# An earlier request for one weight tile, and unread products on TensorE in two waits, in an eight-core state-space block

## The edit

SyncE asks for tile 7 (`G - 1`) right after the store of the cumulative rows, ahead of the wait for that store. Tiles 8 to 11 are asked for after the first broadcast, ahead of the second. TensorE runs three 128 x 512 products of the mask into a bank that nobody reads, once the constants are there and before its first real product, and two more after the last output product, before it waits for x1.

```diff
         sp.wait_ge(scan_done, NCH)
         sp.dma_start(cum_dram, cumT[:, OWN:S]).then_inc(st_cum, 16)
+        load_w(G - 1)
         sp.wait_ge(st_cum, 16)
         sp.wait_ge(x_lo_done, KD)
         load_cum(0)
+        for m in range(G, G + RAW + 1):
+            load_w(m)
         sp.wait_ge(ln_done, 1)
         sp.wait_ge(ratio_done, 1)
         sp.wait_ge(pos_done, 1)
         load_cum(1)
-        for m in range(G - 1, G + RAW + 1):
-            load_w(m)
         for j in range(WO):
             load_wo(j)
...
+        def unread(dst, n):
+            for _ in range(n):
+                nc.tensor.matmul(dst[:, :], mask[:, 0:P], mask[:, :], start=True, stop=True)
+
+        pe.wait_ge(const_done, 1)
+        unread(ps_gate, 3)
         pe.wait_ge(wdt_lo_done, 1)
...
             project_out(j)
 
+        pe.wait_ge(x_tok_done, PAIRS)
+        pe.wait_ge(skip_done, PAIRS)
+        unread(ps_tok, 2)
         pe.wait_ge(x1_done, 1)
```

## What the kernel has to compute

```python
proj = einsum('bsd,ed->bse', x, in_proj_w)
gate, hBC, dt = split(proj)                      # 8192, 8192 + 2*8*128, 128
hBC = silu(causal_conv1d(hBC, conv_w) + conv_b)  # -> hs, Bm, Cm
dt = clip(softplus(dt + dt_bias)); A_dt = dt * -exp(A_log)
A_cum = cumsum(A_dt)                             # inside each chunk
Y_diag = C . B . exp(segsum(A_dt)) . (hs * dt)   # own chunk
Y_off = C . (decayed states of earlier chunks) . exp(A_cum)
g = (Y_diag + Y_off + hs * D) * silu(gate)
out = groupwise_rmsnorm(g) * norm_w @ out_proj_w.T
x = layernorm(x + out)
W1, W2, W3 = (m + mean(|w - m|) * sign(w - m) for each w, m)
x = layernorm(x + (silu(x @ W1.T) * (x @ W3.T)) @ W2.T)
```

## Where the time went without the edit

| what | before |
|---|---|
| time, median of 3 runs | 508.31 us (507.13 to 508.89) |
| time of the profiled execution | 508.63 us |
| span of the profiled execution, core 1 | 506.9 us |
| spans of cores 0 to 7 | 500.6, 506.9, 501.2, 504.6, 499.4, 503.8, 504.2, 501.7 us |
| mean granted clock of cores 0 to 7 | 0.992, 0.982, 0.992, 0.989, 0.991, 0.989, 0.989, 0.989 |
| busy on core 1: PE, DVE, ACT, POOL | 94%, 68%, 63%, 57% |
| chain that ended last | PE 75%, issue 11%, DVE 7%, DMA 3% |
| median time to landing of a weight tile (w_raw) | 4.9 us |
| of a group's cumulative rows | 7.9 us |

### One profiled run, no edit

The page is one execution under the profiler, slowest core; times in us unless marked ns, Lnnn a source line. Parts: engine busy times, 40 slices in busy tenths (PEclk is TensorE's granted clock), DMA queues, the critical chain, the costliest instruction groups (busy, mean ns, idle before and its releaser), DMA issues.

```text
span 506.9 us, 6924 instructions; the slowest of 8 cores (499.4 to 506.9 us)
## 1 busy us (share of the span) xinstructions
PE 477.6 (94%) x2433; PEld 373.4 (74%) x2433; DVE 343.6 (68%) x539; ACT 320.4 (63%) x551; POOL 289.8 (57%) x178
## 2 busy tenths in 40 slices
PE   2999789999999999999999999999999999987995
PEld 1788668888887888888878888888788887743542
DVE  2588477679575847775775658575857766868841
ACT  3766585698779677956977696679677843220110
POOL 1574577759848676777578576948676653200000
PEclk9999797999999999999999999999999999998999
DMA  7527484536865884777399939885984532549000
GB/s 187 188 84 194 151 294 154 183 121 195 311 207 152 247 285 152 249 233 256 118 311 281 340 106 335 274 296 129 290 260 158 186 107 75 201 122 347 3 0 21
DMA packets 35890, 98.87 MB, mean 195 GB/s; under 512 B 3728, under 2 KB 10256, under 8 KB 34832
## 3 DMA queue, kind: packets, MB, share of 16 engines
q1 hardware_dynamic: 35856, 98.43, 59.9%
HBM read 98.08 MB, written 0.33 MB: 194 GB/s over the span
## 4 chain that ended last, share of the span: by engine, by line
PE 75%; issue 11%; DVE 7%; DMA 3%; ACT 2%; POOL 1%; SPq 0%; POOLq 0%; DVEq 0%; ACTq 0%
PE bank L61 15%; PE bank L63 15%; PE bank L62 15%; PE bank L970 10%; PE bank L943 8%; PE bank L909 5%; PE bank L947 5%; DVE conv L519 2%; DMA attn<-in_xT 2%; DMA attn<-cum_rows 1%; PE bank L959 1%; DVE attn L641 1%; PE bank L895 1%; DVE cT L519 1%; POOL w_lo L777 0%
## 5 line engine op out<-in xcount | busy, mean ns | idle before, releaser
L777 POOL TENSOR_TENSOR w_lo<-w_raw,w_hi 128x1024 fp32r<-128x1024 f32 x72 | 177.4, 2465 | 78.6 <-ACT w_hi L362 78.6
L61 PE MATMUL bank<-x_hi,w_hi 128*128 128x512 f32 (+1 forms) x324 | 133.6, 412 | 17.0 <-DVE x_lo L633 9.8
L519 DVE SCALAR_TENSOR_TENSOR conv<-bank,par,conv 128x511 f32<-128x511 f32 (+2 forms) x192 | 143.2, 746 | 4.9 <-ACT conv L367 0.4
L63 PE MATMUL bank<-x_hi,w_lo 128*128 128x512 f32 (+1 forms) x324 | 127.5, 393 | 0.0
L62 PE MATMUL bank<-x_lo,w_hi 128*128 128x512 f32 (+1 forms) x324 | 127.4, 393 | 0.0
L559 DVE TENSOR_TENSOR x_tok<-bank,w_tab 128x512 f32<-128x512 f32 x64 | 44.0, 688 | 93.0 <-PE bank L909 93.0
L367 ACT ACTIVATE conv<-bank,par 128x512 f32<-128x512 f32 x64 | 49.5, 774 | 87.5 <-PE bank L63 87.5
L61 PEld LDWEIGHTS bank<-x_hi,w_hi 128*128 128x128 f32 x324 | 63.6, 196 | 29.6 <-issue 9.9
L362 ACT ACTIVATE w_hi<-w_raw 128x1024 fp32r<-128x1024 f32 x72 | 75.4, 1047 | 3.6 <-DMA w_raw<-in_w_tiles 3.6
L943 PEld LDWEIGHTS bank<-x_tok,attn 128*128 128x128 f32 x384 | 52.7, 191 | 28.9 <-issue 26.6
L63 PEld LDWEIGHTS bank<-x_hi,w_lo 128*128 128x128 f32 x324 | 63.3, 195 | 13.4
(11 more groups left out here) (127 smaller groups left out, 610.7 us busy)
## 6 DMA issues: line engine op xcount, KB each, us to landing
w_raw<-in_w_tiles SPq DMA_DIRECT2D x72, 512.0 KB, 4.9
f_raw<-in_w_ffn SPq DMA_DIRECT2D x48, 448.0 KB, 5.1
wo_raw<-in_w_out SPq DMA_DIRECT2D x58, 256.0 KB, 5.5
attn<-cum_rows SPq DMA_DIRECT2D x8, 1024.0 KB, 7.9
w_early<-in_w_ffn SPq DMA_DIRECT2D x4, 896.0 KB, 7.7
attn<-in_w_ffn SPq DMA_DIRECT2D x4, 896.0 KB, 14.1
w_middle<-in_w_ffn SPq DMA_DIRECT2D x2, 896.0 KB, 6.7
x_tok<-in_w_ffn SPq DMA_DIRECT2D x2, 896.0 KB, 8.2
```

Source lines behind the costliest of these rows:

```text
L61: nc.tensor.matmul(dst, st_hi, mv_hi, start=first, stop=False)
L63: return nc.tensor.matmul(dst, st_lo, mv_hi, start=False, stop=last)
L519: return nc.vector.scalar_tensor_tensor(out=acc, in0=src[:, lo - d:lo - d + n], scalar=scale, in1=acc, op0=ALU.mult, op1=ALU.add)
L777: nc.gpsimd.tensor_tensor(w_lo[m % SPLIT][:, :], w_raw[m % RAW], w_hi[m % SPLIT][:, :].bitcast(F32), ALU.subtract).then_inc(w_lo_done, 1)
```

## On the chip

The kernel now needs 0.73% less time.

| | before | after |
|---|---|---|
| median of all executions | 508.09 us (14) | 506.09 us (14) |
| ratio of undisturbed executions, 95% interval | 1 | 0.9927 (0.9903 to 0.9951) |
| profiled execution | 508.63 us | 507.37 us |
| its slowest span | core 1, 506.9 us | core 3, 505.6 us |
| spans of cores 0 to 7 | 500.6, 506.9, 501.2, 504.6, 499.4, 503.8, 504.2, 501.7 | 498.9, 500.2, 505.5, 505.6, 497.9, 498.7, 498.8, 500.7 |

The kernel is 0.73% faster, about 3.7 us: 0.9927 of 508.09 is 504.4 us. Both medians include one execution of over 560 us; the ratio leaves that out, and two others after (507.29 and 507.62 us) with it. The other 13 executions after fall into two groups: seven from 501.1 to 504.9 us, and six from 507.3 to 507.9 us. In each of the six, two neighbouring cores (0 and 1, or 2 and 3) are mostly 5 to 8 us over the others, at a mean granted clock of at most 0.978.

What follows compares the result with a forecast made beforehand. The prediction took most of the kernel to be bound by TensorE, so early idle is paid in full. 508.3 us less 4.8 and 0.5 gave 503.0 us, range 500.5 to 506.0 us.

Steps and rivals of the forecast that it cites:

- Step 1: Core 1 near 53 us: requesting the tile first cuts TensorE's wait from 3.5 to 1.3 us; with clock, 4.8 us.
- Step 2: At the start: three unread products fill time before x arrives; idle of about 2.7 us stays, so nothing gained.
- Step 3: At the end, around the 2.7 us wait for x1: two unread products shorten the idle, counted as 0.5 us.
- The way to the other side: Clock falls move onto both remaining gaps, second broadcast collides with next tiles: gain lost, 510 us; slower given 0.03.

## Afterwards

### Why the total held while its terms did not

The forecast was 503.0 us from 508.3, with a range of 500.5 to 506.0; the comparison gives 504.4 us. The total fell in the range, but it was put together wrongly: one saving was booked too high, one at nothing and one far too low, and a loss in the tail was not foreseen. That these nearly cancel is luck.

**What caused the measured gain.** Three savings of similar size on each core, of which the two made by unread products are together the larger, less what a lower granted clock takes in the tail (the stretch from x1 to the end). Here a low pair is two neighbouring cores that both run the tail at a granted clock of 0.81. In executions with no low pair the kernel before took 508.2 and 508.4 us on two chips and the whole change 503.2 us; with one, 511.6 and 511.8 us against 507.6 and 507.5. By the mean span of the cores that kept their clock (502.3 us before), the requests alone took 0.7 us, the products at the start alone 1.4, those at the end alone 1.7, and all together 3.5 (498.8 us); among the cores with the low clock (508.7 us before) it was 1.4, 1.5 and 1.6, together 3.9 (504.8 us). These are means over whichever cores kept or lost their clock, not the same cores each time. The time of the slowest core fell by 0.27% with the requests alone, by 0.39% with the products at the start alone, by 0.09% (no clear change) with those at the end alone, by 0.46% with requests and start, and by 0.52% with everything on another chip, against 0.73% in the first comparison.

**Step 1: the last B and C tile is late, on the slowest core by 3.5 us, and asking for it first removes that. Right in mechanism.** From the store of the cumulative rows to the copy of the scale table the slowest core took 38.2 us and now all cores take 34.0 us. With that one tile alone moved, the stretch was 33.94 to 33.97 us on all eight cores, so its place behind the two broadcasts was the whole cause, and the fall of the clock after the long wait is in the 4.2 us. The forecast priced the two at 2.2 and 2.6 us, 4.8 in all.

The price of the wait came from the wrong row: the 1.3 us that was to be left of it is a wait of core 0 at 26.0 us for an earlier tile. At the last B and C tile core 0 waited 0.46 us, and that is what is left on every core now. Both waits of core 0 in the kernel before:

```profile
26.00 0.50 PE L61 MATMUL bank<-x_hi,w_hi 128*128 128x512 f32 x1 [1.30 <-POOL w_lo L777]
52.83 0.50 PE L61 MATMUL bank<-x_hi,w_hi 128*128 128x512 f32 x1 [0.46 <-POOL w_lo L777]
```

Taken product by product, core 1, the slowest, was 0.9 us behind core 0 at 51.5 us, 3.9 us after its wait, 6.3 us after the slow products, and 5.1 us at the copy of the scale table. So the wait cost 3.1 us and the clock 2.4, and 1.2 us came back by itself, in part because core 0 then had 0.7 us to wait for VectorE and core 1 had not. The forecast had the wait too small and the part that comes back not at all.

**What failed in step 1: the saving was booked in full on the time.** Only the cores with the long wait had it; at an equal clock the mean core gained 0.7 to 1.4 us. And with the requests alone the kernel took 510.36 us, 0.27% less, while the mean over all cores rose from 504.5 to 506.3 us. In the kernel before, neighbouring cores are up to 7.6 us apart when they reach x1, in the main since some waited for the tile and some did not. With the tile in time they arrive closer together, 0.3 to 1.5 us apart in the trace, and the granted clock falls to 0.81 in the feed-forward part on both cores of a pair: 83% of the pairs against 29% before on one chip, 90% against 35% on the other with the tile alone. At 0.81 the tail takes 54.3 to 56.2 us instead of 47.9 to 49.3 us.

**Step 2: the products at the start gain nothing, since an idle stretch before the main run of products stays. Wrong.** Idle of 1.3 to 3.4 us does stay in the kernel after, and still the first real products run wholly or partly at the full rate, 0.23 us apart instead of 0.43. The forecast had no term for the half rate there, which before held for at least seven of the first twelve products on every core, on the way to the dt chain that paces everything up to the store. The step from the last quarter of x to the read of the sum fell from 3.1 to 2.0 us in the mean. A part is given back: where the sum is read early, tile 0 is not yet split, TensorE waits up to 3.8 us for it, and the clock falls, so that the store comes up to 23.0 us after that read instead of 22.1. In the mean of the profiled cores the store comes at 36.4 us with the products and at 37.1 without. The Trainium skill, TensorE: Matmul & The Clock Gate, What's actually happening, says that the slow clock is the default and that activity releases it. By that rule activity ahead of the data can be of use, and the trace agrees: on five of eight cores with the start products alone, at least ten of the twelve first products took 0.5 us or less (0.63 us is the half rate), and on no core of the kernel before more than four.

**Step 3: the products at the end save 0.5 us. Right in direction, far too small.** The wait for x1 fell from 2.7 to 1.0 us and the clock no longer fell right after it on seven of eight cores (five of eight when the whole change ran again), where before it fell on all eight (0.50 on core 0 from 452 to 456 us). The tail went from 47.9 to 49.3 us down to 46.3 us, 1.6 to 3.0 us, and at the clock of 0.81 by 2 to 3 us. Alone, these products still left the time of the slowest core where it was (ratio 0.9991, 0.9961 to 1.0022), as low pairs became more frequent with them. The mis-sized term took one core's 1.7 us and multiplied it by a guess of how often it would be saved; the windows of the other cores were there to be read, and each showed the fall.

**The way to the other side** was a collision of the second broadcast with the next tiles and falls of the clock in the remaining gaps, for 510 us. The stretch to the scale table shows no collision: 34.0 us on every core. The clock did fall more often at the next gap, the 2.7 us for the convolution near 71 us: on seven of eight cores after against four before. It is a small loss: from the table to x1 a core of the kernel before took 380.4 to 380.5 us without that fall and 381.6 to 382.9 us with it, and the mean of the eight cores rose from 381.2 to 381.5 us. What held the time back is another thing, the clock of 0.81: six of thirteen executions had a low pair and took 507.3 to 507.9 us, while the others had 501.1 to 504.9 us.

**What stays open.** That cores in step bring the 0.81 is a correlation. In the five traces without products at the end, nine of the ten low pairs reached x1 within 1.46 us of each other and the tenth 1.96 us apart, and the ten pairs at full clock 1.52 us or more (each core timed from its own start). The executions of the kernel before point the same way: where the spans of a pair differ by at most 1 us, 13 of 18 pairs were low, otherwise 49 of 178. With the products at the end the order is not kept: pairs 3.2 and 2.9 us apart were low on one chip, and one 0.35 us apart was not in the first comparison. The products at the end alone also raised the share, from 29% to 75%. No kernel was run that sets the cores apart on purpose. Chips or occasions differ too: with the same whole change 6 of 52 pairs were low in the first comparison, whose chip is not on record, and 36 of 48 in the second.

### What to carry to other kernels

When all cores must be done, first ask which of them have the wait that you remove, and what the others have in its place: a cure for the late cores alone brings them level and no further. Read the granted clock and the spacing of the products on every core ahead of each dense run of products; where TensorE idles for a few microseconds before it, a few unread products can take 1 to 3 us off what follows, and they need not fill the idle time. Then look at the slowest core: here part of each gain went back to a lower granted clock in the tail. Compare executions with that clock and without it apart, as the two mix in the median.

### What the runs showed of the hardware

- A third level of the granted clock: 0.81 beside 1.00 and 0.50 (2.4 and 1.2 GHz). It begins 4.4 to 12.6 us after a core's first product of the feed-forward part, on the 34 cores that show it (products from 453.6 us, 0.81 from about 458 us on core 2 after; from 454.5 and about 462 us on core 0 with the requests alone), holds to within 4 us of the end, and costs about 5 to 8 us in a tail of 46 to 49 us. The Trainium skill, TensorE: Matmul & The Clock Gate, Seeing it yourself, describes a peak-current limiter that grants 13/16 of the clock to a whole die some 5 to 20 us after a third core of it starts dense matmuls. The level agrees, and so roughly does the delay, if it is counted from the feed-forward part; all eight TensorEs had been busy for some 400 us before it (96% of the span on core 3 after) without that level. The reach does not agree: cores 2 and 3 were at 0.81 while 0 and 1 of the same die had 1.00 from 458 us on, with dense products on all four. In all eight traces each of the pairs 0-1, 2-3, 4-5 and 6-7 had both cores at 0.81 or neither. The two cores of a pair fall within 0.3 us of each other, also where one came to x1 3.2 us after the other. Cores 0 and 1 with the products at the end alone:

```profile
463.00:465.00 2.00, 2.00 (x7) 1.04 (x6) 2.00 (x5) 0.63 (x1) 0.00 (x0) 1.00 0.03 8
465.00:467.00 2.00, 2.00 (x8) 1.08 (x7) 1.33 (x4) 0.37 (x1) 0.00 (x0) 0.84 0.00 0
```

```profile
463.00:465.00 2.00, 2.00 (x6) 0.95 (x5) 1.58 (x3) 0.00 (x0) 0.00 (x0) 1.00 1.05 399
465.00:467.00 2.00, 2.00 (x6) 1.04 (x5) 2.00 (x5) 0.53 (x1) 0.00 (x0) 0.86 0.82 300
```

- The clock's column is blind at the start: on core 0 of the kernel before it reads 1.00 from 8 to 16 us, while the products stand 0.43 us apart, as later at a granted 0.50 (core 1 after, from 11 to 13 us). The spacing tells the rate there.

```profile
8.00:16.00 8.00, 6.76 (x17) 4.97 (x18) 2.69 (x4) 4.49 (x7) 2.36 (x1) 1.00 1.01 276
```

- An unread product of 128 x 512 plain f32 leaves two records, and three of them take 4.3 to 5.5 us at the start, so they end at 7.1 to 8.3 us, while the first real product can start at about 7 us on the earliest cores. On five of 32 cores it was late for that, 0.33 to 0.52 us after its quarter of x instead of 0.15.
